# Thirteen lookups by one-hot products instead of ten, with two copied out at a time

## The diff under test

Tables 1, 4 and 5 (1,250 rows, so 10 chunks each) join the one-hot lookups; 14 tables are left to gather, in four groups, the last of two tables. For the three larger tables ScalarE makes two of the ten one-hot chunks. The one-hot chunks of both engines lie in one ring of 26 chunks instead of three places for each engine. Lookups go to four banks, and ScalarE copies two of them at once into neighbouring columns. The weights are loaded behind the eighth table instead of behind the third. The order of TensorE, ScalarE and VectorE behind the lookups is rewritten: pair products are cut less finely. Lines that only follow from the new sizes are left out of the diff.

```diff
-CHUNKS = 8
-ONEHOT = [3, 6, 7, 8, 12, 13, 17, 18, 21, 24]
+ONEHOT = [3, 6, 7, 8, 1, 12, 13, 4, 17, 18, 5, 21, 24]
+CHUNKS = [10 if f in (1, 4, 5) else 8 for f in ONEHOT]
...
-    HOTS = 3
-    BY_DVE = 7
-    BY_ACT = CHUNKS - BY_DVE
+    WEIGHTS_AFTER = 7
+    MOST = max(CHUNKS)
+    HOTS = 26
+    BY_ACT = [2 if n > 8 else 1 for n in CHUNKS]
+    BY_DVE = [n - a for n, a in zip(CHUNKS, BY_ACT)]
+    FIRST = [sum(CHUNKS[:i]) for i in range(NHOT + 1)]
+    MADE_DVE = [sum(BY_DVE[:i]) for i in range(NHOT + 1)]
+    MADE_ACT = [sum(BY_ACT[:i]) for i in range(NHOT + 1)]
+    OWNER = [i for i in range(NHOT) for _ in range(CHUNKS[i])]
...
-            return psG[1][:, i % 2, :]
+            return psG[i // 2 % 2][:, i % 2, :]
...
-            return hot_dve[:, i % HOTS, c, :] if c < BY_DVE else hot_act[:, i % HOTS, c - BY_DVE, :]
+            return hots[:, (FIRST[i] + c) % HOTS, :]
...
-        AFTER = [[], [0], [1], [2], [], [3], [4], [5], [], [6, 7]]
+        AFTER = [[0], [], [1], [2], [3], [4], [], [5], [6], [7], [8], [], [9]]
         def by_dve(t, g):
-            return (t, g) in ((2, 2), (2, 4), (3, 1), (3, 3), (3, 4))
+            return (t, g) in ((2, 3), (3, 1), (3, 3))
...
+                sp.dma_start(small[:, i % RING, 0:CHUNKS[i], :], smalls[:, FIRST[i]:FIRST[i + 1], :]
...
+            def load_weights():
...
+                if i == WEIGHTS_AFTER:
+                    load_weights()
...
-                if i >= 2:
-                    pe.wait_ge(lookup_kept, i - 1)
+                if i >= 4:
+                    pe.wait_ge(lookup_kept, 2 * (i // 2 - 1))
...
-            gram_products(0, 0, 16)
-            turn_group(1, 3)
-            turn_group(1, 4)
-            gram_products(0, 16, EACH)
-            gram_products(1, 0, 4)
-            turn_group(2, 0)
-            gram_products(1, 4, 12)
-            turn_group(2, 1)
-            gram_products(1, 12, 20)
+            gram_products(0, 0, EACH)
+            turn_group(2, 2)
+            gram_products(1, 0, 16)
             turn_feat(0)
-            gram_products(1, 20, 26)
-            layer1(0, (0,))
-            gram_products(1, 26, EACH)
-            layer1(0, (1, 2, 3))
-            turn_group(2, 2)
+            gram_products(1, 16, EACH)
+            layer1(0, (0, 1, 2, 3))
             turn_group(2, 3)
-            layer2(0, (0,))
-            turn_group(2, 4)
-            layer2(0, (1,))
-            gram_products(2, 0, 4)
             turn_feat(1)
-            gram_products(2, 4, 10)
+            layer2(0, (0, 1))
+            layer1(1, (0, 1, 2, 3))
             layer3(0)
-            layer1(1, (0,))
-            gram_products(2, 10, 16)
-            layer1(1, (1,))
+            gram_products(2, 0, EACH)
+            layer2(1, (0, 1))
             turn_group(3, 0)
-            gram_products(2, 16, 22)
-            layer1(1, (2,))
-            gram_products(2, 22, 28)
-            layer1(1, (3,))
-            gram_products(2, 28, EACH)
+            layer3(1)
+            turn_feat(2)
             turn_group(3, 1)
-            layer2(1, (0, 1))
+            layer1(2, (0, 1, 2, 3))
+            layer2(2, (0, 1))
             turn_group(3, 2)
-            turn_feat(2)
-            layer3(1)
+            layer3(2)
             turn_group(3, 3)
-            layer1(2, (0,))
-            turn_group(3, 4)
-            layer1(2, (1,))
-            gram_products(3, 0, 10)
-            layer1(2, (2,))
-            gram_products(3, 10, 20)
-            layer1(2, (3,))
-            gram_products(3, 20, EACH)
-            layer2(2, (0, 1))
+            gram_products(3, 0, EACH)
             turn_feat(3)
-            layer3(2)
             layer1(3, (0, 1, 2, 3))
...
-                if i >= HOTS:
-                    dve.wait_ge(looked_up, i - HOTS + 1)
-                for c in range(BY_DVE):
-                    nc.vector.tensor_scalar(hot_dve[:, i % HOTS, c, :], spread[:, i % RING, :], row_no[:, c:c + 1],
+                for c in range(BY_DVE[i]):
+                    if FIRST[i] + c >= HOTS:
+                        dve.wait_ge(looked_up, OWNER[FIRST[i] + c - HOTS] + 1)
+                    nc.vector.tensor_scalar(hot(i, c), spread[:, i % RING, :], row_of(row_no, i, c),
...
-            def keep_lookup(i):
-                act.wait_ge(looked_up, i + 1)
-                nc.scalar.copy(cols[:, :, NGATHER + i], ps_lookup(i)).then_inc(lookup_kept, 1)
+            def keep_lookups(i, n):
+                act.wait_ge(looked_up, i + n)
+                nc.scalar.copy(cols[:, :, NGATHER + i:NGATHER + i + n],
+                               psG[i // 2 % 2][:, 0:n, :].rearrange("p f b -> p b f")).then_inc(lookup_kept, n)
...
-                keep_lookup(i)
+                if i % 2 == 1:
+                    keep_lookups(i - 1, 2)
+                elif i == NHOT - 1:
+                    keep_lookups(i, 1)
                 for q in AFTER[i]:
                     if not by_dve(q // NG, q % NG):
                         keep_group(q // NG, q % NG)
-            keep_group(1, 3)
-            keep_group(1, 4)
-            keep_group(2, 0)
+            keep_group(2, 2)
             pack_pairs(0)
-            keep_group(2, 1)
             pack_pairs(1)
             keep_h1(0)
-            keep_group(2, 3)
             act.wait_ge(w2_in, 48)
             keep_h2(0)
-            keep_group(3, 0)
             keep_h1(1)
             pack_pairs(2)
+            keep_group(3, 0)
             keep_h2(1)
+            keep_h1(2)
             keep_group(3, 2)
-            keep_h1(2)
+            keep_h2(2)
```

More of the change, by code:

```diff
@@ L71, in dlrm_tower @@
         spread = sb("spread", [P, RING, BATCH], i32)
[L72 to L82, removed]
+        SIZES = sorted(set(CHUNKS))
+        rowI = sb("rowI", [P, len(SIZES), MOST], i32)
+        row_no = sb("row_no", [P, len(SIZES), MOST])
+        row_neg = sb("row_neg", [P, len(SIZES), MOST])
+        small = sb("small", [P, RING, MOST, DIM])
+        high = sb("high", [P, 2, MOST, DIM], fp32r)
+        low = sb("low", [P, 2, MOST, DIM], fp32r)
+        hots = sb("hots", [P, HOTS, BATCH], fp32r)
+        away = sb("away", [P, max(BY_ACT), BATCH])
         cols = sb("cols", [P, BATCH, SLOT])
@@ L168, in hot, with row_of @@
         def hot(i, c):
-            return hot_dve[:, i % HOTS, c, :] if c < BY_DVE else hot_act[:, i % HOTS, c - BY_DVE, :]
+            return hots[:, (FIRST[i] + c) % HOTS, :]
+        def row_of(rows_at, i, c):
+            return rows_at[:, SIZES.index(CHUNKS[i]), c:c + 1]
         WARM = 17
-        AFTER = [[], [0], [1], [2], [], [3], [4], [5], [], [6, 7]]
+        AFTER = [[0], [], [1], [2], [3], [4], [], [5], [6], [7], [8], [], [9]]
         def by_dve(t, g):
-            return (t, g) in ((2, 2), (2, 4), (3, 1), (3, 3), (3, 4))
+            return (t, g) in ((2, 3), (3, 1), (3, 3))
         def moved(dve, t, g):
@@ L190, in load_small @@
                              ).then_inc(spread_in[i % RING], 16)
-                sp.dma_start(small[:, i % RING, :, :], smalls[:, i, :, :]
+                sp.dma_start(small[:, i % RING, 0:CHUNKS[i], :], smalls[:, FIRST[i]:FIRST[i + 1], :]
                              ).then_inc(small_in[i % RING], 16)
@@ L195, in _ @@
                 load_small(i)
[L196 to L204, removed]
+            def load_weights():
+                sp.dma_start(feat[:, :, PAIRS:PAIRS + DENSE],
+                             dense_ctx.rearrange("(t p) f -> p t f", p=P)).then_inc(dense_in, 16)
+                sp.dma_start(w1[:, 0:KC - 1, :],
+                             W1[0:(KC - 1) * P, :].rearrange("(c p) n -> p c n", p=P)).then_inc(w1_in, 16)
+                sp.dma_start(w1[0:KLAST - 1, KC - 1, :], W1[(KC - 1) * P:PAIRS + DENSE, :]).then_inc(w1_in, 16)
+                sp.dma_start(w1[KLAST - 1:KLAST, KC - 1, :], b1).then_inc(w1_in, 16)
+                sp.dma_start(w2[:, :, :], W2.rearrange("(c p) n -> p c n", p=P)).then_inc(w2_in, 16)
+                sp.dma_start(w3[:, :], W3).then_inc(w2_in, 16)
+                sp.dma_start(b2c[:, :], b2).then_inc(w2_in, 16)
             for i in range(RING, NHOT):
                 sp.wait_ge(low_made, i - RING + 1)
-                sp.wait_ge(hot_made_dve, (i - RING + 1) * BY_DVE)
-                sp.wait_ge(hot_made_act, (i - RING + 1) * BY_ACT)
+                sp.wait_ge(hot_made_dve, MADE_DVE[i - RING + 1])
+                sp.wait_ge(hot_made_act, MADE_ACT[i - RING + 1])
                 load_small(i)
+                if i == WEIGHTS_AFTER:
+                    load_weights()
             sp.wait_ge(y_kept, TILES)
@@ L219, in _ @@
                                     base=0, pattern=[[-1, P]], channel_multiplier=1).then_inc(ident_set, 1)
-            nc.gpsimd.iota(rowI[:, :], pattern=[[1, CHUNKS]], base=0, channel_multiplier=CHUNKS
-                           ).then_inc(row_ids, 1)
+            for k, n in enumerate(SIZES):
+                nc.gpsimd.iota(rowI[:, k, :], pattern=[[1, MOST]], base=0, channel_multiplier=n).then_inc(row_ids, 1)
```

(85 more changed lines are left out.)

## The program it belongs to

```python
e = jnp.stack([tbl_f[ids[:, f]] for f in range(27)], axis=1)   # 512 x 27 x 128
z = einsum('bnd,bmd->bnm', e, e)[:, pairs]                     # 512 x 351
h = concatenate([z, dense_ctx], axis=1)                        # 512 x 367
h = maximum(h @ W_top1 + b_top1, 0)                            # 512
h = maximum(h @ W_top2 + b_top2, 0)                            # 256
y = h @ W_top3
```

## The kernel as it stood

| what | us |
|---|---|
| time, median of three | 123.5 |
| profiled execution, its span | 122.9 |
| PE busy | 96.2 (78%) |
| DVE busy | 54.6 (44%) |
| ACT busy | 51.3 (42%) |
| POOL busy | 80.4 (65%) |
| first one-hot instruction of DVE starts | 6.12 |
| last lookup's copy to `cols` starts | 55.18 |
| last gather's instruction starts | 102.20 |
| DVE idle until a DMA brought `spread`, ahead of one-hot products | 5.7 |
| transposes of gathered rows on PE (68) | 13.0 |

### One profiled run, no edit

How to read it: one execution, slowest core, us unless ns; L and a number is a source line. 1 busy time by engine, 2 the same in 40 slices (tenths; PEclk the granted TensorE clock), 3 DMA queues, 4 the chain that set the end, 5 groups by cost and what they waited for, 6 DMA issues and landing times.

```text
span 122.9 us, 3379 instructions
## 1 busy us (share of the span) xinstructions
PE 96.2 (78%) x1474; PEld 80.5 (66%) x1474; DVE 54.6 (44%) x108; ACT 51.3 (42%) x80; POOL 80.4 (65%) x75
## 2 busy tenths in 40 slices
PE   5959996099799999998272749939999443999993
PEld 5948783086688888785152538929788333998691
DVE  5299980999459999900005001521203320304300
ACT  5095960982778989816030411221211510003431
POOL 2789997798888779887777878787877774000000
PEclk9999999968999999999975555995899985599999
DMA  2899999646826761112121212121211112000000
GB/s 55 195 364 360 300 265 365 249 139 229 252 89 167 241 235 45 36 36 60 45 71 48 64 48 64 48 64 43 65 52 48 59 48 64 0 5 5 0 0 1
DMA packets 7332, 13.90 MB, mean 113 GB/s; under 512 B 2789, under 2 KB 3301, under 8 KB 7318
## 3 DMA queue, kind: packets, MB, share of 16 engines
q1 hardware_dynamic: 5142, 9.24, 24.5%
q0 software_dynamic: 2176, 4.46, 12.1%
HBM read 13.69 MB, written 0.00 MB: 111 GB/s over the span
## 4 chain that ended last, share of the span: by engine, by line
POOL 63%; issue 17%; PE 12%; DMA 4%; POOLq 1%; ACT 1%; DVE 1%
POOL rows L233 63%; PE psH L287 3%; PE psG L326 2%; DMA rows<-table_dram,idx 2%; DMA idx<-ids_dram 2%; PE psT L287 1%; PE psG L287 1%; PE psT L250 1%; POOLq L59 1%; DVE turned L428 1%; ACT feat L511 1%; PE psA L306 1%; PE psH L298 1%; PE psA L298 1%; ACT h L531 0%
## 5 line engine op out<-in xcount | busy, mean ns | idle before, releaser
L233 POOL DMA_INDIRECT rows<-table_dram,idx x68 | 79.6, 1171 | 22.0 <-issue 20.4
L461 DVE TENSOR_SCALAR hot_dve<-spread,row_no 128x512 fp32r<-128x512 int32 x70 | 28.7, 483 | 5.7 <-DMA spread<-onehot_ids_dram 5.7
L250 PE MATMUL psT<-ident,rows 128*128 128x128 f32 x68 | 13.0, 312 | 19.0 <-DMA rows<-table_dram,idx 19.0
L250 PEld LDWEIGHTS psT<-ident,rows 128*128 128x128 f32 x68 | 8.7, 156 | 22.1 <-DMA rows<-table_dram,idx 21.4
L263 PE MATMUL psG<-hot_dve,high 128*128 128x512 f32 x70 | 19.6, 422 | 1.5 <-ACT high L538 1.5
L499 ACT COPY cols<-psT 128x512 f32<-128x512 f32 (+1 forms) x15 | 8.7, 582 | 23.2 <-PE psT L250 23.0
L266 PE MATMUL psG<-hot_dve,low 128*128 128x512 f32 x70 | 17.8, 394 | 0.0
L326 PE MATMUL psG<-cols 128*32 128x27 f32 x1024 | 14.7, 208 | 2.4 <-issue 2.3
L326 PEld LDWEIGHTS psG<-cols 128*32 128x32 f32 x1024 | 12.5, 125 | 5.7 <-issue 4.8
L263 PEld LDWEIGHTS psG<-hot_dve,high 128*128 128x128 f32 x70 | 13.2, 198 | 4.5 <-ACT high L538 1.7
L428 DVE STREAM_TRANSPOSE turned<-psG 128x864 f32<-128x864 f32 x4 | 4.3, 1083 | 26.4 <-PE psG L326 26.4
(11 more groups left out here) (43 smaller groups left out, 64.9 us busy)
## 6 DMA issues: line engine op xcount, KB each, us to landing
small<-smalls_dram SPq DMA_DIRECT2D x10, 512.0 KB, 6.3
spread<-onehot_ids_dram SPq DMA_DIRECT2D x10, 256.0 KB, 5.3
rows<-table_dram,idx POOLq DMA_INDIRECT x68, 2.4
w<-w_dram SPq DMA_DIRECT2D x2, 512.0 KB, 7.4
w<-w_dram SPq DMA_DIRECT2D x1, 222.0 KB
idx<-ids_dram SPq DMA_DIRECT2D x1, 54.0 KB, 2.0
feat<-dense_dram SPq DMA_DIRECT2D x1, 32.0 KB, 8.2
w<-b_dram SPq DMA_DIRECT2D x1, 2.0 KB
```

What stands on the lines that cost most here:

```text
L233: pool.indirect_dma_start(rows[:, t % ROW_TILES, s, :], None, tables[f], bass.IndirectOffsetOnAxis(ap=idx[:, t, f:f + 1], axis=0)).then_in ...
L250: last = nc.tensor.transpose(psT[g % 2][:, i, :], rows[:, t % ROW_TILES, f, :], ident[:, :])
L461: nc.vector.tensor_scalar(hot_dve[:, i % HOTS, c, :], spread[:, i % RING, :], row_no[:, c:c + 1], None, ALU.is_equal).then_inc(hot_made_dv ...
```

## A guess before measuring

The prediction took the kernel before to be bound by GpSimd's gathers, and TensorE to be the limit behind the lookups after the change. 66 us of lookups, 42 of TensorE work and 5 of waits made 113 us, range 107 to 119.

## Timing with the edit

The change made the kernel slower: 135.72 us, the median of four runs (132.59 to 138.71), against 123.05 us (122.43 to 123.62). The profiled execution of the changed kernel took 134.46 us, its span is 132.7 us.

What follows compares the result with a forecast made beforehand.

Steps and rivals of the forecast that it cites:

- from TensorE's work to its time: Behind the lookups, from 66 us: TensorE is the limit, with 42 us of work and 5 us of waits to 113 us.
- 42 us of TensorE's work: Behind the lookups: pair products 14.7, layers 11.9 and 8.5 us, some 22 transposes at 0.2 us and feature turns.
- 5 us of waits: Last tile's chain: 10.8 us from block transposes to the end, about 6 of it matmuls; the coarser order may wait more.
- gathers off the path: GpSimd: twelve gathers fewer save at least 15 us; the last lands near 88 us, ahead of TensorE's order.
- the lookups: Thirteen tables paced by VectorE take 54 to 56 us from 6.1 us and end near 66 us, where they ended near 56.
- The price of a table: VectorE in the lookups: an eighth chunk and a subtraction a quarter larger make 4.7 us of a ten-chunk table.
- The early waits of VectorE for `spread`: Start of the lookups: early waits on DMA, 5.7 us, mostly go as weights come later; without that lookups end at 70.
- the slow gathers: GpSimd: 1.47 us a gather, with the slow ones under the early loads.
- the clock: Behind the lookups: a steadier TensorE may keep the clock that fell to half near 60 to 75 us.
- The strongest way to slower: Lookups stall on loads until 72 us, half clock covers most of the 42 us behind; ends near 126 us; slower 0.02.

## Afterwards

### Why the prediction was wrong

The forecast was 113 us, faster with a chance of 0.95. The kernel took 135.7 us and was 9% slower.

**The main cause.** In the changed kernel layers 2 and 3 of the third tile no longer stand behind the last tile's pair products. With those two layers alone put back, the stretch from layer 1 of the third tile to the end fell from 26.5 to 19.5 us, and the kernel took 126.9 us. In three other runs that left these layers as changed it took 25.5 to 26.0 us. Nothing else in the program is left to run while VectorE turns the last blocks and ScalarE copies them; without layer 2 in that gap TensorE idled 2.2 us there, 1.2 us ahead of layer 3 and 0.9 us ahead of layer 2, and behind these waits the granted clock fell to 0.58 between 120 and 125 us, so that the last layer 1 took 5.3 us instead of 3.1. With the whole old order behind the lookups, in which the last tile's pair products are also mixed with layer 1 of the third and its groups turned earlier, the stretch took 17.1 us; what these two do alone was not tried. In the kernel before it took 18.5.

**The step that failed: from TensorE's work to its time.** The forecast added up 66 us to the end of the lookups, 42 us of TensorE's work and 5 us of waits. Measured were 71.6 us, 43.0 us busy and 18.1 us idle, so 13.1 of the 19.7 us missed lie in the waits. The 5 us were the last tile's waits in the kernel before, where layer 2 of the third tile filled them, and the coarser order was put down as "may wait a little more". The forecast read what TensorE does in the new order, but not what it can't do while it waits.

That the work came out at 42 us is in part luck. The two rows taken for the layers, 11.9 and 8.5 us, hold 72 of the 96 matmuls of layer 1 and 56 of the 64 of layer 2; with layer 3 some 7 us were left out. In turn pair products and these rows came to 30.6 us instead of 35.1, with the granted clock at 0.90 and 0.87 in the two windows from the first pair product on, where the longer one before had 0.78.

**Right: gathers off the path.** Twelve gathers fewer were to save 15 us and the last to land near 88 us. It started at 88.3 instead of 102.2 us, and GpSimd's share of the chain fell from 63% to 19%.

**Right in kind, short in size: the lookups.** They were to end near 66 us, paced by VectorE; the first pair product came at 71.6. The price of a table was right (VectorE 4.74 us for ten chunks, 4.7 forecast). The early waits of VectorE for `spread`, 5.7 us before, went as forecast: 2.4 us are left, all ahead of its first one-hot instruction. What failed is that TensorE's waits for gathered rows among the lookups had no term. They took 4.2 us (5.7 before), and behind the longest, 3.0 us, the next lookup took 5.3 us instead of 3.8 at a lower clock (0.72 between 24 and 30 us). The two, 4.2 and 1.5 us, are about the 5.6 us missed. The same late gather stopped ScalarE, which copies the turned group, and through it VectorE, which waited 3.4 us for ScalarE's `high` then and 7.1 us in all. The forecast put the slow gathers down to the early loads. The traces don't bear that out: gathers took 0.94 us beside loads of 245 GB/s while VectorE did nothing, and 1.28 to 2.02 us beside VectorE's lookup work when the loads were over.

So the lookups ended 14.9 us later than before, which ate the whole gain of the gathers, 13.2 us: up to layer 1 of the third tile the changed kernel was 1.8 us behind. With the old order behind the lookups and groups turned one lookup later it measured 0.988 of the time before (0.980 to 0.997), with a median of 124.7 us: the trade of gathers for lookups is worth about nothing by itself.

**Half right: the clock.** It was to be steadier where it had fallen to half. From the first pair product to layer 1 of the third tile it rose from 0.78 to 0.90, and over the span from 0.889 to 0.936. But it fell to 0.66 between 100 and 105 us and to 0.58 between 120 and 125 us, each time behind waits of over 2 us, and in the last stretch it was 0.87 instead of 0.93.

**The rival half came true.** The strongest way to slower had the lookups end at 72 us, as they did, and the half clock over most of what follows, which ends near 126 us. The span ended at 132.7, beyond that, although the clock was 0.90 and 0.87 there on average. Most of the rest was idle time: 18.1 of 61.1 us.

**Unmixed pair products.** Where TensorE has nothing but pair products to run, it waits for its own instructions, 8.9 us in all (2.3 before). Eighteen needless matmuls put among the first of them changed that stretch from 12.8 to 12.7 us. But with the pair products of the first three tiles mixed with layers as before, and nothing else changed, the kernel took 134.0 us. The stretch up to layer 1 of the third tile then took 31.7 us, and 31.7 to 34.6 us unmixed, so no gain is shown there.

### What to carry to other kernels

When a transfer is taken off the path, add up the next engine's stretch with its waits: go through its new order and ask at each wait for another engine what else is left to run. The last independent piece of work belongs in the gap of the last long hand-over to other engines, and it is worth more than its own length when the clock falls in the gap: here layers of 2.0 and 0.6 us, moved there, gave back 7.0 us. Cut the trace at the same two points of the program in both kernels; here that put 8.0 of 9.8 us into a stretch in which the engine that the change relieved has no work at all.

### What the runs showed of the hardware

TensorE ran out of instructions in streams of small float32 matmuls. Its five waits for nothing that the profile shows lasted 1.35 to 2.34 us. The first three stood 256 instructions apart, and from one resumption to the next it took 3.6 and 3.7 us (75.72, 79.30, 83.03 us); eighteen needless matmuls put among them changed the stretch from 12.8 to 12.7 us. The page has the transfers:

```profile
q8 instruction: 12, 0.20, 0.6%
```

Twelve packets of 16,384 bytes stand against 3,044 matmuls and weight loads, 11.9 times 256; the kernel before has eleven for 2,948, 11.5 times 256. Around the first three waits they start 3.6 to 3.7 us apart, and each of the five waits ends 1.4 to 1.6 us after one has landed. The Trainium skill, "Runtime: NRT & Kernel Launch", section "Instruction fetch mechanics", says that instructions are refilled in blocks of 256 and that crossing into a new block is mostly hidden. The trace agrees with the 256; as to the hiding, five of these waits showed, 8.9 us in all.

Gathers slow down beside VectorE's lookup work: GpSimd's instruction took 0.94 us where VectorE did nothing, with loads at 245 GB/s or without, and up to 4.0 us among the one-hot instructions. Over the eight traces 194 of the 206 gathers that ran beside a one-hot instruction took more than 1.0 us, and 14 of the 254 others. TensorE waited for gathered rows 4.1 to 7.5 us in five executions with the same lookups, and 9.0 us in one with later turns. How much of a late row is the slow instruction and how much its transfer, whose median from issue to landing rose from 2.4 to 4.4 us, was not tried.
